# A fused adaLN attention and MLP layer on one core: values' second copies one unit later, fifth slot's row maxima sent by SyncE, four turned column groups spread over four units, the last stack's ones filled later

**Profiler page.** One profiled execution on the slowest core, in us unless ns is written; L12 is line 12 of the kernel. 1 busy time (PEld: TensorE's weight loads), 2 busy tenths in 40 slices (PEclk: granted clock), 3 DMA queues, 4 the chain that ended last, 5 costly groups with the idle time before them and its releaser, 6 DMA issues. The chain is left out here.

```text
span 1472.2 us, 30356 instructions
## 1 busy us (share of the span) xinstructions
PE 1429.3 (97%) x12048; PEld 1282.3 (87%) x12048; DVE 1109.3 (75%) x1955; ACT 811.0 (55%) x1468; POOL 447.0 (30%) x450
## 2 busy tenths in 40 slices
PE   8989999999999999999899999989999999999998
PEld 4578888787888888887799999989999999999998
DVE  4588777787778787778976766897766667688887
ACT  3266666666666766677655555574434333454331
POOL 3276666667666766666200000000000000000000
PEclk9999999999999999999999999999999999999999
DMA  8534454434444444455444444445755566589885
GB/s 279 151 96 102 98 128 102 112 93 116 95 109 99 113 102 95 109 123 157 154 152 164 169 172 173 181 158 193 274 199 191 203 222 243 196 313 303 302 295 179
DMA packets 126894, 247.15 MB, mean 168 GB/s; under 512 B 13977, under 2 KB 36505, under 8 KB 126753
## 3 DMA queue, kind: packets, MB, share of 16 engines
q1 hardware_dynamic: 122720, 241.56, 52.6%
q10 hardware_dynamic: 4032, 3.66, 0.8%
HBM read 114.58 MB, written 79.72 MB: 132 GB/s over the span
## 5 line engine op out<-in xcount | busy, mean ns | idle before, releaser
L572 POOL TENSOR_TENSOR prob_lo<-prob,prob_hi 128x512 f16<-128x512 f32 x256 | 301.5, 1181 | 149.8 <-ACT prob L705 148.9
L698 ACT ACTIVATE prob_hi<-key_score 128x512 f16<-128x512 f32 x320 | 191.3, 598 | 131.9 <-PE key_score L1039 130.6
L2502 PE MATMUL sum_b<-op,w 128*128 128x256 f32 x1728 | 218.0, 284 | 1.6 <-DVE op L2004 1.3
L926 PE MATMUL lin<-h_parts,wqk 128*128 128x512 f32 x768 | 215.7, 404 | 3.5 <-POOL h_parts L532 2.8
L2502 PEld LDWEIGHTS sum_b<-op,w 128*128 128x128 f32 x1728 | 211.4, 192 | 2.7 <-DVE op L2004 1.5
L880 DVE TENSOR_REDUCE row_max<-score 128x1 f32<-128x512 f32 (+2 forms) x384 | 180.2, 498 | 22.9 <-PE score L1026 22.7
L705 ACT ACTIVATE prob<-key_score 128x512 f32<-128x512 f32 x320 | 190.7, 596 | 0.0
L926 PEld LDWEIGHTS lin<-h_parts,wqk 128*128 128x128 f32 x768 | 140.4, 192 | 32.6 <-DVE h_parts L753 4.7
L1026 PE MATMUL score<-stack 96*128 96x512 f32 (+3 forms) x512 | 154.8, 363 | 0.0
L2502 PE MATMUL sum_e<-op,w 128*128 128x256 f32 x1152 | 146.8, 284 | 3.3 <-issue 1.4
L2502 PE MATMUL sum_a<-op,w 128*128 128x256 f32 x1152 | 145.5, 284 | 0.9 <-issue 0.8
(11 more groups left out here) (166 smaller groups left out, 2590.4 us busy)
## 6 DMA issues: line engine op xcount, KB each, us to landing
stack<-qk_parts SPq DMA_DIRECT2D x384, 128.0 KB, 2.4
late_op_whole<-y_dram SPq DMA_DIRECT2D x40, 512.0 KB, 5.0
y_dram<-u_c SPq DMA_DIRECT2D x32, 512.0 KB, 3.2
blk<-y_dram SPq DMA_DIRECT2D x32, 512.0 KB, 4.1
y_dram<-y_sum SPq DMA_DIRECT2D x24, 512.0 KB, 3.1
x_tiles<-x SPq DMA_DIRECT2D x32, 256.0 KB, 3.3
attn_dram<-o_rows SPq DMA_DIRECT2D x32, 256.0 KB, 2.5
x_dram<-res_tiles SPq DMA_DIRECT2D x8, 1024.0 KB, 8.5
```

The costliest lines, as they stand in the source:

```text
L572: nc.gpsimd.tensor_tensor(prob_lo[:, key[1] % 2, u, :], prob[:, u, :], prob_hi[:, key[1] % 2, u, :], ALU.subtract).then_inc(lo_pool, 1)
L698: nc.scalar.activation(prob_hi[:, q % 2, u, :], bank[:], ACT.Exp, scale=SOFTMAX_SCALE, bias=P_SHIFT)
L926: mm = nc.tensor.matmul(lin_bank_of((QK, f))[:], wqk[:, wl, c, at:at + P], h[:, hl, c, :], start=(c == 0 and k == 0), stop=(c == NC_ - 1 a ...
L2502: mm = nc.tensor.matmul(dst, w[:, wl, c, cols], data[:, dl, c, :], start=begin, stop=end, skip_group_check=again)
```

**Old kernel.**

| | before |
|---|---|
| median of 3 runs | 1472.52 us (1472.03 to 1473.81) |
| profiled execution, its own time | 1473.96 us |
| span of the profile | 1472.2 us |
| PE / DVE / ACT / POOL busy over the span | 97% / 75% / 55% / 30% |
| 200 to 300 us, inside the attention | PE 98.41, DVE 79.50, ACT 69.03, POOL 65.09 us busy |
| 500 to 600 us, inside the attention | PE 98.26, DVE 79.40, ACT 69.02, POOL 68.50 us busy |
| 700 to 800 us, the end of the attention | PE 95.19, DVE 79.61, ACT 57.34, POOL 8.94 us busy |
| mean granted TensorE clock | 0.993 of full |

**Computes.**

```python
h = _layernorm(x) * (1 + ca) + sa
q, k, v = jnp.split(jnp.einsum('btc,fc->btf', h, W_attn), 3, axis=-1)      # to (b, head, t, 32)
att = jnp.einsum('bhqd,bhkd->bhqk', q, k)
att = jax.nn.softmax(jnp.where(causal, att, -jnp.inf) / jnp.sqrt(32.))
out = jnp.einsum('bhqk,bhkd->bhqd', att, v)
x = x + ga * jnp.einsum('btc,oc->bto', out, W_proj)
h = _layernorm(x) * (1 + cb) + sb
x = x + gb * mlp(h)                                                         # 512 -> 1024 -> 1024 -> 512
```

**Patch.** Four things are changed, all in the attention. The turns of the four channel groups stand in units 1, 2, 3 and 4 of the fifth slot, where they stood in units 2, 3, 3 and 4. ScalarE's copy of a value unit's middle part is made one unit after that of its high part, behind the unit's exponentials and ahead of its other items, where it came straight after the high part. In the fifth slot of every batch entry SyncE issues the two DMAs of row maxima, where ScalarE did (in the last entry SyncE already issued those of four later slots). And GpSimd fills the ones of the last stack in batch entry 0 at unit 2 of the sixth slot, where it did so at the start of the fifth, without its wait for the value units.

```diff
--- before.py
+++ after.py
@@ -145,7 +145,7 @@
 STATS_AT = [(2, 7, 1), (2, 7, 3), (1, 0, 1), (1, 0, 3)]
 NORM_AT = [(1, 1, 1), (1, 1, 3), (1, 3, 1), (1, 3, 3)]
 PER_SLOT = (4, 6, 6, 6, 6, 6, 7, 7)
-TURN_AT = (2, 3, 3, 4)
+TURN_AT = (1, 2, 3, 4)
 CARRIED_AT = (0, 0, 1, 1)
 SLOT_ORDER = [(NEXT_FROM + i) % PAIRS for i in range(PAIRS)]
 WORK = {p: [[] for _ in range(UNITS)] for p in SLOT_ORDER}
@@ -319,7 +319,7 @@
 
     def rows_on_sync(b, p):
 
-        return b == B - 1 and NEXT_FROM < p <= PAIRS
+        return p == NEXT_FROM or b == B - 1 and NEXT_FROM < p <= PAIRS
 
     def store_unit(b, p):
 
@@ -337,6 +337,16 @@
         if p >= NEXT_FROM and not more:
             return late
         return late + [(b + 1 if p >= NEXT_FROM else b, item) for item in WORK[p][u]]
+
+    def work_before(b, p, u, more):
+
+        if u:
+            return work(b, p, u - 1, more)
+        if p:
+            return work(b, p - 1, UNITS - 1, more)
+        if b:
+            return work(b - 1, PAIRS - 1, UNITS - 1, True)
+        return [(0, item) for item in before_first()]
 
     def before_first():
 
@@ -481,7 +491,7 @@
                         cols = slice(g * P, (g + 1) * P)
                         sp.dma_start(attn_dram[done[0], :, cols].rearrange("(t p) n -> p t n", p=P),
                                      o[:, g % 2]).then_inc(o_out[g % 2], 16)
-                    if u == 2 and not first and rows_on_sync(b, p):
+                    if u == 2 and rows_on_sync(b, p):
                         n, q = behind(b, p, 1, first)
                         sp.wait_ge(turn_taken, 1 + PAIRS * n + q + 1)
                         for part in range(2):
@@ -558,14 +568,13 @@
                     pool.wait_ge(v_split, values_until(1))
                     ones(2)
                     pool.wait_ge(ones_ready, 4)
-                if first and p == 4:
-                    pool.wait_ge(mod_mm, 6)
-                    pool.wait_ge(gates_out, 16)
-                    pool.wait_ge(v_split, values_until(4))
-                    pool.wait_ge(lo_pool, 3 * len(LO_ON_POOL))
-                    ones(3)
-                    pool.wait_ge(ones_ready, 1 + GROUPS)
                 for u in range(UNITS):
+                    if first and (p, u) == (5, 2):
+                        pool.wait_ge(mod_mm, 6)
+                        pool.wait_ge(gates_out, 16)
+                        pool.wait_ge(lo_pool, 4 * len(LO_ON_POOL) + sum(w < 2 for w in LO_ON_POOL))
+                        ones(3)
+                        pool.wait_ge(ones_ready, 1 + GROUPS)
                     key = behind(b, p, 2, first)
                     if key and u in LO_ON_POOL:
                         pool.wait_ge(prob_ready, KEY_CREDITS + unit_no(*key, u) + 1)
@@ -624,9 +633,12 @@
                     return ap.rearrange("p (h d) -> p h d", d=D)
                 hs = slice(g * H // 2, (g + 1) * H // 2)
                 nc.scalar.copy(v[:, t, hs, D:2 * D], heads(lin_bank_of((V, g, t))[:, 0:C // 2])).then_inc(lin_act, 1)
+
+            def v_middle_parts(n, g, t):
+                hs = slice(g * H // 2, (g + 1) * H // 2)
+                rest = full[:, ORDER.index((V, g, t)) % 2, 0:C // 2].rearrange("p (h d) -> p h d", d=D)
                 act.wait_ge(lin_taken, LIN_CREDITS + lin_no(n, (V, g, t)) + 1)
-                nc.scalar.copy(v[:, t, hs, 2 * D:3 * D], heads(full[:, ORDER.index((V, g, t)) % 2, 0:C // 2]))\
-                    .then_inc(v_mid_ready, 1)
+                nc.scalar.copy(v[:, t, hs, 2 * D:3 * D], rest).then_inc(v_mid_ready, 1)
 
             def after_item(n, item, very_first=False):
                 if not last_item(item):
@@ -704,6 +716,9 @@
                             act.wait_ge(lo_pool, len(LO_ON_POOL) * (PAIRS * n + q) + LO_ON_POOL.index(u) + 1)
                         nc.scalar.activation(prob[:, u, :], bank[:], ACT.Exp, scale=SOFTMAX_SCALE, bias=P_SHIFT)\
                             .then_inc(prob_ready, 1)
+                    for n, item in work_before(b, p, u, more):
+                        if item[0] == V and last_item(item):
+                            v_middle_parts(n, item[1], item[2])
                     turned = behind(b, p, 1, first)
                     if u == 2 and turned and not rows_on_sync(b, p):
```

**Outcome.** Change in run time: -0.25%.

The changed kernel takes 1469.16 us, the median of 16 runs (1466.84 to 1471.10), beside 1471.85 us of the kernel before (16 runs, 1470.40 to 1474.36). The ratio is 0.9975, with a 95% interval of 0.9967 to 0.9982: faster by 2.6 to 4.9 us, where 9 us were forecast. The two medians themselves are 2.7 us apart (0.9982), which is the small end of that interval.

A forecast was written before the change was run, and what follows sets the result against it. TensorE was taken to bound the attention, so only shortening its few waits would help. The sum was 1472.5 - 12.7 + 3 + 0.5 for leftovers, given as 1463.5 us, between 1458 and 1469.5 us.

The forecast's parts named there:

- 12.7 us of TensorE's waits at the third turn: In seven fifth slots, TensorE's waits for VectorE's high part, 1.8 us each; nearly all was expected to go.
- some 3 us through ScalarE: Cost in the fifth slots: new ScalarE idle time reaching TensorE through later exponentials, 2 to 3 us over seven slots.
- a part that the forecast had put at nothing: Later middle copies of value units: free ScalarE of 28.7 us of waiting, off TensorE's path, so counted as nothing.
- its rival: Slots with values: GpSimd and ScalarE delay exponentials, TensorE waits 0.5 us in some 30 units; 1476 us, slower given 0.05.
- the move of the row maxima to SyncE: Maxima DMAs moved off ScalarE: relieves it and may take up to 1.3 us of TensorE's wait for them.
- ScalarE's second modulation: In unit 2 of each fifth slot, it waits for GpSimd's 0.66 us subtraction: about 0.9 us of new ScalarE idle time.

**Why the prediction was too high on the gain.**

**What was forecast.** That the change would take nearly all of 12.7 us of TensorE's waits at the third turn, give back some 3 us through ScalarE, and end at 1463.5 us (1458 to 1469.5). It measured 1469.16 us beside 1471.85 us, at a ratio of 0.9975 (0.9967 to 0.9982). That is the forecast direction and 0.3 us inside the range, but with a third of the forecast gain, and from a part that the forecast had put at nothing; so its place in the range is luck. The forecast's terms add up to 1463.3 us, not 1463.5 us, and 30 units of 0.5 us against a gain of 12.7 us give 1474.8 us for its rival, not 1476 us; neither slip matters here.

**The main cause of what was measured.** ScalarE's copy of each value unit's middle part was moved one unit later, and this made the gain: over batch entries 1 to 6 the kernel took 475.9 us with the later copies and 478.3 us without them, all else kept. The wait that the change was aimed at was not what bounded the time: with that wait back at 1.3 us, no time was lost.

**The step that failed: 12.7 us of wait were taken for 12.7 us of time.** TensorE did wait at the third turn in each batch entry, 1.5 to 1.7 us in six of them and 2.6 us in the first, and that wait is gone. But right behind it, at the first query projection of the sixth slot, TensorE was bound by another branch of the same chain: first high part, GpSimd's low part (1.28 us), third modulation (0.78 us), third high part (0.81 us). The profile before showed it as a 0.34 us wait of the weight load, with the matmul engine shown as busy. So a batch entry could only gain what the third high part moved. In an undisturbed entry it moved from 11.59 to 11.30 us after the start of the fifth slot, and the fifth and sixth slots together went from 21.34 to 21.05 us. This holds in batch entry 5 of all kernels that were run but one: the two slots take 9.75 to 9.84 us more than the time at which the third high part begins. The exception (value copies back in place, 10.07 us) spent 0.4 us more in the sixth slot's second unit, and what held it there is not shown.

**The turns gave nothing.** With the turns put back and all else of the change kept, the kernel took 1468.8 us (0.9970), with a 1.32 us wait at the third turn and slots shorter by 0.13 us. With the spread turns alone it took 1475.4 us, slower than before (ratio 1.0016, 1.0007 to 1.0025): the first turn's high part stands ahead of the row maxima in VectorE's order, and ScalarE, which waited for these and then spent 1.29 us on two DMA issues, came to the second modulation after 1.79 us idle.

**The gain came from a part that was counted as nothing.** The forecast saw the 28.7 us that ScalarE waits for VectorE ahead of the middle copies, called them off TensorE's path and counted nothing. With the later copies and the later ones of the last stack alone the kernel took 1466.3 us (ratio 0.9958, 0.9942 to 0.9975), while 10.3 us of the turn waits stayed. ScalarE no longer stands still for VectorE's rest of a value unit (28.7 us of such waits before, none after). In the fifth slot its next high part of the values, its issue of the row maxima and its first modulation each come 0.26 to 0.28 us sooner, so the third high part comes 0.28 us sooner too. The second slot shrinks from between 9.61 and 9.73 us in entries 2 to 6 to 9.44 us. With the copies put back in place and the rest of the change kept, the gain was gone (1471.6 us, 0.9984 to 1.0002). The later ones were not run apart; their one visible effect was a wait of 0.6 us in entry 0.

**A loss that the prediction did not see: entry 0.** It gave the move of the row maxima to SyncE up to 1.3 us of gain. TensorE's waits for maxima grew from 1.3 to 3.1 us instead. In entry 0 SyncE was still issuing the last stack's twelve DMAs (9.00 us), the maxima were sent 3.6 us after they were ready, TensorE waited 1.80 us, and the clock stood at 1.2 GHz for 3.4 us behind it; the slot took 13.04 us instead of 9.68 us. With entry 0's maxima back on ScalarE the 1.80 us wait and the fall were gone, the fifth and sixth slot of entry 0 took 2.3 us less, and the kernel took 1467.7 us, 1.5 us less (the intervals of the two ratios, 0.9962 and 0.9975, overlap). In the other entries, with the turns in their old units, the move to SyncE was worth 0.15 us each.

**What held.** ScalarE's second modulation did wait for GpSimd's subtraction, 0.83 us where 0.9 us was forecast. But taking that wait away gained 0.15 us a batch entry only, since GpSimd's low part of the first turn, queued behind the same delayed copy, held the third modulation instead. The rival of the forecast, later copies delaying every slot with values, did not come: those slots are as long as before or shorter, but for one eighth slot (9.85 us where the others take 9.47), in which the weight load waited 0.43 us for row maxima.

**The clock.** A fall below is a stretch of 3.4 us at 1.2 GHz instead of 2.4 GHz. By the mean granted clock of a run, at 0.996 the 5 runs of before that came with the experiments have a median of 1472.2 us and the 3 of after 1470.2 us; at 0.997, 4 and 7 runs, 1470.8 and 1469.1 us. So at equal clock the change is worth about 2 us, as far as so few runs, taken at different times, can tell. The rest of the 2.6 to 4.9 us goes with the clock: the mean over the runs rose from 0.9949 (those of before, 35 runs) to 0.9966 (16 runs), and 0.001 of it is worth about 1 us in these medians. In the profile before, two falls of 1.6 us each came behind 1.7 us waits at the third turn; in the kernels with the change or parts of it there is none in entries 1 to 6. Whether the shorter waits prevent the falls is open, as no run tested it alone. The runs of the kernel before ranged from 0.992 to 0.998, so the same waits go with more falls or with fewer. Entry 0 of the kernel before had a wait of 2.6 us with no fall, and a fall late in the attention (673.9 us) had no such wait before it.

The tally from the two profiles: entries 1 to 6 take 5.6 us less, of which 3.2 us are the two falls that are gone, and entry 0 takes 3.1 us more, of which 1.6 us are its new fall. That is 2.5 us of the 2.9 us between the two spans. Without the falls it is 2.4 us won and 1.5 us lost, so 0.9 us, beside the 1.7 to 2.1 us of the runs at equal clock; a late DMA of row maxima in the fifth slot of entry 2 after, and one in the second slot of entry 1 before, move such sums by about 0.5 us each.

**What to carry to other kernels.**

A wait of the bottleneck engine is worth what its next wait on the same chain lets through: before summing it, follow the event that ends it into all its branches, and look at the weight loads too, where the matmul engine is shown as busy. Take parts of a change apart when they touch one slot; here the part aimed at the largest wait gave nothing, and the one counted as nothing gave the gain. Before moving a DMA to another engine's queue, read that queue in the first and the last pass as well, where it can be busy though it is free in all others.

**What was not expected of the hardware.**

Issuing one of the stack's DMAs held SyncE for 0.75 us (12 in 9.00 us), and with the turns spread alone a pair of row maxima took ScalarE 1.29 us, in which it started nothing else. So each of these issues was longer than an exponential of 128 x 512 (0.60 us). In the kernel before, one exponential ran beside the same pair. The granted clock fell to 1.2 GHz for 3.4 us behind waits as short as 1.7 to 1.8 us, though not behind each of them, at a cost of 1.6 us each time. Most slots with no such fall repeat to about 0.1 us from entry to entry, many to 0.02 us, so a profile can tell the worth of a part where medians of a few runs, 1 to 2 us apart by the clock alone, can't. But a slot in which row maxima landed late took up to 0.7 us more (10.32 us beside 9.61 to 9.73 us before, 11.52 us beside 10.98 us after), so several entries have to be read.
